# Gather kernel for two graph networks: which landing POOL waits for ahead of every second group

**Trace summary.** How to read it: one execution, slowest core, us unless ns; L and a number is a source line. 1 busy time by engine, 2 the same in 40 slices (tenths; PEclk the granted TensorE clock), 3 DMA queues, 4 the chain that set the end, 5 groups by cost and what they waited for, 6 DMA issues and landing times.

```text
span 7454.1 us, 114144 instructions
## 1 busy us (share of the span) xinstructions
PE 4937.1 (66%) x25317; PEld 3786.0 (51%) x25540; DVE 3872.7 (52%) x10619; ACT 673.9 (9%) x1598; POOL 3367.1 (45%) x3512
## 2 busy tenths in 40 slices
PE   2677655658778788875566555666776565666665
PEld 1112445546666566755455344555555344555555
DVE  8544345662444334442344455666666455566665
ACT  0011000000000000000000000011121100011111
POOL 0000355545555455545555555554442465554442
PEclk9955777769888889987777788888888787887887
DMA  1111322214333333323232343333332343333331
GB/s 45 35 52 69 117 73 83 87 53 138 116 119 119 112 111 112 118 73 117 87 94 74 92 115 110 106 105 94 91 93 69 92 119 109 104 101 93 94 90 53
DMA packets 308015, 695.47 MB, mean 93 GB/s; under 512 B 68843, under 2 KB 118116, under 8 KB 306526
## 3 DMA queue, kind: packets, MB, share of 16 engines
q0 software_dynamic: 146944, 381.90, 18.3%
q10 hardware_dynamic: 94612, 196.31, 7.8%
q1 hardware_dynamic: 66250, 114.82, 5.4%
HBM read 624.93 MB, written 67.83 MB: 93 GB/s over the span
## 4 chain that ended last, share of the span: by engine, by line
PE 32%; DVE 23%; another core or an unknown queue 18%; issue 14%; DVEq 8%; ACT 2%; DMA 1%; ACTq 1%; POOL 0%; SPq 0%; POOLq 0%
PE acc_ps L1902 8%; PE acc_ps L1819 4%; PE bank L1882 3%; PE q_ps L1809 3%; DVE dots L1007 2%; DVE wide L1004 2%; DVE masks L822 2%; DVE even_rows L596 2%; PE bank L1944 2%; DVE masks L802 1%; DVE msg L1019 1%; PE bank L1867 1%; PE acc_ps L1779 1%; DVEq L480 1%
## 5 line engine op out<-in xcount | busy, mean ns | idle before, releaser
L1405 POOL DMA_INDIRECT ring<-rows,idx_stage x3360 | 3328.9, 991 | 2703.2 <-issue 1099.1
L1902 PE MATMUL acc_ps<-ring,masks 128*128 x4800 | 1086.6, 377 | 419.7 <-DVE masks L802 329.4
L802 DVE SCALAR_TENSOR_TENSOR masks<-dst_f,neg_first,lane 128x256 f32<-128x256 f32 x1200 | 547.5, 484 | 1391.1 <-PE acc_ps L1902 668.2
L1819 PE MATMUL acc_ps<-msg,masks 128*128 x3904 | 689.8, 330 | 736.1 <-DVE msg L1019 592.6
L1902 PEld LDWEIGHTS acc_ps<-ring,masks 128*128 128x128 f32 x4800 | 876.4, 225 | 576.8 <-issue 502.2
L1819 PEld LDWEIGHTS acc_ps<-msg,masks 128*128 128x128 f32 x3904 | 611.4, 229 | 882.4 <-issue 874.2
L1809 PE MATMUL q_ps<-odd_rows,conv_only 128*128 (+1 forms) x3904 | 683.1, 337 | 410.5 <-DVE conv_only L810 353.5
L1809 PEld LDWEIGHTS q_ps<-odd_rows,conv_only 128*128 128x128 f32 x3904 | 624.9, 246 | 457.0 <-issue 453.0
L1390 POOL COPY idx_stage<-src_idx 128x28 int32 (+1 forms) x126 | 32.0, 254 | 1281.9 <-DVE bias_part L741 809.6
L822 DVE SCALAR_TENSOR_TENSOR masks<-dst_f,neg_first,lane 128x512 f32<-128x512 f32 x488 | 366.9, 752 | 295.2 <-remote 221.1
L810 DVE TENSOR_SCALAR conv_only<-conv_only,node_id 128x512 f32 x488 | 243.7, 499 | 483.4 <-remote 219.1
(11 more groups left out here) (304 smaller groups left out, 6209.9 us busy)
## 6 DMA issues: line engine op xcount, KB each, us to landing
conv_only<-dst_rows SPq DMA_DIRECT2D x394, 256.0 KB
ring<-rows,idx_stage POOLq DMA_INDIRECT x3360
adjacency<-odd_rows ACTq DMA_DIRECT2D x10, 3136.0 KB, 8.9
conv_only<-adjacency ACTq DMA_DIRECT2D x70, 384.0 KB
msg<-adjacency ACTq DMA_DIRECT2D x60, 384.0 KB
wide<-adjacency ACTq DMA_DIRECT2D x60, 384.0 KB
turn_b<-adjacency ACTq DMA_DIRECT2D x60, 384.0 KB
part<-adjacency ACTq DMA_DIRECT2D x30, 448.0 KB
```

The source lines that it names most:

```text
L802: return vec.scalar_tensor_tensor(out=to, in0=dst_f[:, bass.ds(col + 2 * h, 2)].unsqueeze(2).broadcast_to([P, 2, P]), scalar=neg_first[:, ...
L1405: pool.indirect_dma_start(ring[:, j, 0:WIDTH[p]], None, tables[p][:, :], bass.IndirectOffsetOnAxis(ap=idx_stage[:, half, j:j + 1], axis=0) ...
L1819: ins = pe.matmul(acc(t, 0, MSG), masks[:, u, j, :], msg[:, bass.ds(g & 1, 1), j, :].rearrange("p a m -> p (a m)"), start=False, stop=fina ...
L1902: ins = pe.matmul(to, masks[:, u, j, :], rhs, start=False, stop=final and j == GC - 1)
```

**Timings so far.**

- median of 3 executions: 7448.27 us (7438.85 to 7468.73)
- the profiled execution, its own time: 7455.87 us
- its span in the profile: 7454.1 us
- granted TensorE clock, mean: 0.809
- PE busy: 4937.1 us (66%)
- DVE busy: 3872.7 us (52%)
- POOL busy: 3367.1 us (45%), 3512 instructions, of which 3360 gathers
- ACT busy: 673.9 us (9%)
- gathers' queue (q0): 146944 packets, 381.90 MB, 18.3% of 16 engines' span

**Computes.**

```python
# four convolutions; N = 6250 nodes, E = 100000 edges, self loops are added
h = x @ W
msg = h[src] * norm[:, None]
out = jax.ops.segment_sum(msg, dst, num_segments=n_nodes)      # + b, gate, layer norm, elu

# two attention layers
att = jnp.einsum('ehd,ehd->eh', q[dst], k[src]) / scale
...
ex = jnp.exp(att - m[dst])
s = jax.ops.segment_sum(ex, dst, num_segments=n)
alpha = ex / (s[dst] + 1e-16)
msg = (v[src] * alpha[:, :, None]).reshape(-1, D)
aggr = jax.ops.segment_sum(msg, dst, num_segments=n)
```

**Change tried.** Ahead of the second, fourth and sixth group of a lap (q = 1, 3, 5) POOL waited for `landed[q * GC - 2]`, the third of the four gathers of group q - 1. Now it waits for `landed[(q - 1) * GC]`, the first of them. The count waited for, the place of the wait and everything else stay.

```diff
                     if q % 2 == 1:
-                        pool.wait_ge(landed[q * GC - 2], lap * 16 + 16)
+                        pool.wait_ge(landed[(q - 1) * GC], lap * 16 + 16)
                         pool.sem_inc(slots_seen, 1)
                     pool.wait_ge(groups_freed, lap * RG + q + 1)
                     pool.sem_inc(slots_seen, 1)
```

**Effect.** New time over old: 1.032, so slower.

The changed kernel takes 7700.04 us (median of 8; 7683.4 to 7715.4) against 7465.89 us before in the same comparison: ratio 1.032, interval 1.0298 to 1.0342. It is slower by 3.2%, where 7385 us and a gain were forecast. The profiled execution took 7683.44 us.

What follows compares the result with a forecast made beforehand. POOL was held not to be the bound on average; users draining the ring in bursts then stood behind landings. An estimated 67 us saving was booked as 7448 - 63 = 7385 us, between 7300 and 7470.

Steps and rivals of the forecast that it cites:

- What leaves POOL's sequence: POOL's waits for landings (170.9 us) and part of 211 us in issue gaps: 170 to 380 us were to go.
- slack at the ring's limit: Most time leaving POOL's sequence was to return as POOL meeting the seven-group ring's limit sooner and waiting there.
- the chain's unknown 18%: Pieces in the chain that ended last, about 1340 us, read as users standing behind landings after draining the ring.
- if half of the 1340 us runs at POOL's pace and a tenth of it is saved, 67 us go: Estimated gain in starved stretches, where a pair of groups should shrink from 12 to about 10 us.
- VectorE's unnamed wait at L802: Wait of DVE's masks, 515.4 us, for something the profile cannot name; cited as users standing behind landings.
- The rival named for the other side: More gathers queue on DMA engines, POOL's instructions stretch, loads land 2 us later at 50 places: about 7550 us; slower 0.15.

**Why the prediction was wrong.**

**The main cause.** The old wait kept POOL from issuing gathers without a break, and such a break is worth more than POOL's time. In stretches where gathers follow each other 1.25 us apart with 0.30 us between them, the other engines fall behind: TensorE's matmuls that wait for nothing start 0.7, 1.4 or 2.1 us apart, SyncE's instructions 1.4 us apart, and TensorE's semaphore updates are recorded microseconds after its instructions. With the old wait the gap at every second group was 1.2 us or more at 348 of 360 places; with the new one it was 0.30 us unless another wait made it longer (179 places under 0.4 us). The longest unbroken run grew from 12 gathers to 36, the time of TensorE instructions that wait for nothing and start about 0.7 or 1.4 us apart from 59 to 179 us, TensorE's updates recorded over 1.5 us after their instruction's modelled end from 685 to 803, and the kernel from 7465.89 to 7700.04 us. It is the length of the run that counts: in the changed kernel such starts make up about 1% of the time behind the first eight gathers of a run, 11% behind the ninth to twelfth and 21% behind later ones, and the time behind the ninth or a later gather grew from 368 to 1292 us. Three runs show that the gap is the cause. With the changed wait kept and a pause by time alone put behind it at those groups (gaps of 1.2 us or more at 344 of 360), the kernel took 7317.98 us against 7344.53 us for the kernel before in the same comparison, ratio 0.9955. With the old wait ahead of every group, not every second, it took 7108.53 us against 7485.98 us, 0.9507, and such late updates fell to 489. With the change in the attention passes alone it took 7628.37 us, and 159 of its 168 us of added pass time stood in those passes.

**What leaves POOL's sequence (170 to 380 us): right.** Its named waits for landings fell from 170.9 to 25.3 us, and what its gaps with nothing to wait for hold beyond 0.30 us each from 211 to 72 us: 285 us together.

**That most of it is slack at the ring's limit: right, and more than all of it.** POOL's waits for free groups rose by 453.8 us, from 1432.3 to 1886.1 us. That is more than the 285 us it saved, since the users had become slower.

**The step that failed** is the reading of the chain's unknown 18%, put as "if half of the 1340 us runs at POOL's pace and a tenth of it is saved, 67 us go". A gain was booked there, and nothing was put down for what POOL's gathers without a break cost the other engines. Those pieces were taken for users starved of landings. They were not: all of them, 1353 us, are waits for a semaphore that TensorE alone raises, recorded so late that the page names no releaser. Had they been waits for landings, a POOL with more pauses would have made them longer. With the old wait ahead of every group POOL waited 400.8 us for landings, and these pieces fell from 1353 to 592 us (18% to 8% of the span), VectorE's unnamed wait at its attention masks from 221.1 to 33.8 us; in the changed kernel they are 1430 us. VectorE's unnamed wait at L802, 515.4 us, on which the prediction leaned, fell to 397.1 us in the slower kernel, so it is no measure of the loss by itself. (The forecast took off 63 us and not the 67 of its own sum; that changes nothing here.) In the attention passes SyncE, which waits for each group's gathers, hardly ever stood there (46.4 and 69.5 us at its two waits on landings, for 392 groups, before the change); it stood 1355 us for free groups and 912 us for its own row loads.

**The rival named for the other side was right in direction, wrong in its mechanism.** It had the DMA engines' queues fill, POOL's instructions stretch and loads take longer. It gave about 7550 us for that, where 7700.04 us were measured. A gather took POOL 991 ns before and 992 ns after. The gathers' packets took 18.3% of 7454.1 us and 17.7% of 7680.7 us of the engines' time, 1364 and 1359 us, the same. In the median, from its record to the last recorded update of its semaphore, a gather of the first attention pass took 2.78 us before and 2.76 us after, a row load 3.11 and 3.13 us, a dense part 3.92 and 3.82 us. Transfers did not slow; other engines' instructions did.

**TensorE's clock** took a share that was not forecast: the mean granted clock went from 0.809 to 0.792 and its busy time from 4937.1 to 5003.9 us; with the wait ahead of every group they were 0.830 and 4891.0 us. In the 30 us of the changed kernel in which TensorE was busy for 1.76 us it was granted 0.50, its lower level of 1.2 GHz. How much of the 234 us is the clock's was not told apart.

**What stays open.** By what path an unbroken run of gathers slows other engines was not shown. The Trainium skill, page SBUF — State Buffer, section Who interferes with whom, says that TensorE and ScalarE never wait on anyone and that DMA never contends with a compute engine; that section is about ports of SBUF, which no run here tests. As a guide to time it does not hold here, and the measurement decides: TensorE's matmuls with nothing to wait for started up to 2.1 us apart beside POOL's gathers, where the same ones mostly start 0.11 to 0.22 us apart in the kernel before. Nor is it told apart how much of a late semaphore update is a TensorE that ran later than its modelled end, how much late delivery and how much a late record: in the 30 us stretch the packets of two row loads began 1.7 and 1.5 us before the record of the instruction that issued them. All these times were taken with such records being written, so whether the same halts occur without them is open too.

**What to carry to other kernels.**

A wait that seems to cost an engine off the critical path its time can be what leaves the others theirs: look at what the rest do while that engine runs without a gap, before taking the wait away. In this kernel indirect gathers from POOL want a break of 1.2 us or more after four to eight of them, and breaks after every four made it 5% faster. When the chain shows a large share for an unknown queue, find what the waiting engine's semaphore counts and when its maker was really done, before booking the time to a transfer.

**What the runs showed of the hardware that was not expected.**

- Beside back-to-back gathers (0.95 us each, 1.25 us apart) instruction starts on TensorE and SyncE, and in a few places on VectorE, came in multiples of about 0.70 us. On TensorE such steps made 59 us before, 179 us after, 12 us with a wait ahead of every group; on SyncE 190, 291 and 94 us.
- Such starts of TensorE, counted singly, come late in a run of gathers. Share of the time behind gathers 1 to 4, 5 to 8, 9 to 12 and later ones of a run: 1.0, 1.6 and 9.5% in the kernel before (it has no later ones), 0.7, 1.3, 10.9 and 20.6% in the changed one.
- TensorE's updates recorded over 0.4 us after the instruction's modelled end (1055 before, 1162 after) came, in the median, 2.03 us (before) and 2.22 us (after) after the start of the last gather, and 72% and 78% of them fell between two gathers begun more than 1.9 us apart (such stretches hold 45% of the gathers' time in both). TensorE's ends are modelled, so single values are rough, and this is a tendency, not a proof of what releases an update.
- Against the kernel before, which has gaps of 1.2 us or more after about every eight gathers, gaps of 0.6 to 0.9 us after every four took 1.014 of the time, gaps by time of mostly 1.2 us or more after every eight 0.996, and the old wait's gaps after every four 0.951.
- A register load on POOL's sequencer took 0.29 us, where 80 of VectorE's, at one line, took 0.94 us or more, and two of them disappear under a running gather.
